# Attention loop of a two-layer kernel: weighted sum in two halves, pairs of maxima at four places of a step

## The edit

The weighted sum of a step is issued as two parts of 256 queries each (the same columns in total, twice as many matmuls). The first pair of maxima of a step stood ahead of the scores and the second behind them; now a pair stands at one of four places: ahead of the scores, between the two pairs of scores, behind them, or between the halves of the weighted sum. Pair m is put at m x 237 / 395 steps, and the fraction picks the place. Three steps in a row have their pairs at places (0, 3), (1, 3) and (2), and this repeats 79 times in a batch. The number of pairs in each step is as before. The order on VectorE and ScalarE is unchanged.

```diff
@@ -98,12 +98,29 @@
 FILLED = GROUPS * KC - KC - 3
 
 
+PLACES = (0.1, 0.3, 0.5)
+
+
+def places():
+
+    found = {}
+    for m in range(MTILES):
+        at = m * FILLED / MTILES
+        found.setdefault((int(at), sum(at % 1 >= one for one in PLACES)), []).append(m)
+    return found
+
+
+MAXIMA_AT = places()
+
+
+def maxima_at(step, place):
+
+    return MAXIMA_AT.get((step, place), [])
+
+
 def tiles_of_step(step):
 
-    def upto_step(n):
-        return min(MTILES, -(-MTILES * n // FILLED))
-
-    return range(upto_step(step), upto_step(step + 1))
+    return [m for place in range(4) for m in maxima_at(step, place)]
 
 
 def early_banks(i, slot):
@@ -1658,16 +1675,19 @@
                         last = mm(score_banks(entry)[:, side, :], k1[rows, g, key], full[rows, :], start=True, stop=True)
                     last.then_inc(s["s_ps"], 1)
 
-                def weighted(step):
+                def weighted(step, part):
 
                     grp, kc = divmod(step, KC)
-                    pe.wait_ge(s["s_read"], s_entry(b, "pair", step, 1) + (1 + S_RING))
+                    some = slice(part * QB // 2, (part + 1) * QB // 2)
+                    if part == 0:
+                        pe.wait_ge(s["s_read"], s_entry(b, "pair", step, 1) + (1 + S_RING))
                     if kc == 0:
                         pe.wait_ge(s["osb1"], b * GROUPS + grp + 1)
                     for h in range(G):
-                        last = mm(banks[HB * h:HB * (h + 1), O_BANK, :], v1[:, kc, grp % KV, :], probs[step % PROBS_RING][:, h, :],
-                                  start=kc == 0, stop=kc == KC - 1, skip_group_check=True)
-                    last.then_inc(s["av"], 1)
+                        last = mm(banks[HB * h:HB * (h + 1), O_BANK, some], v1[:, kc, grp % KV, :], probs[step % PROBS_RING][:, h, some],
+                                  start=kc == 0 and part == 0, stop=kc == KC - 1, skip_group_check=True)
+                    if part == 1:
+                        last.then_inc(s["av"], 1)
 
                 def shift_rows(pu):
 
@@ -1723,15 +1743,20 @@
                 pe.wait_ge(s["xres"], (b + 1) * TILES + W)
                 for step in range(STEPS):
                     grp, kc = divmod(step, KC)
-                    tiles = tiles_of_step(step)
-                    for m in tiles[:1]:
+                    for m in maxima_at(step, 0):
                         maxima(m)
-                    for pair in range(2):
-                        scores(step, pair)
-                    for m in tiles[1:]:
+                    scores(step, 0)
+                    for m in maxima_at(step, 1):
+                        maxima(m)
+                    scores(step, 1)
+                    for m in maxima_at(step, 2):
                         maxima(m)
                     if step >= 1:
-                        weighted(step - 1)
+                        weighted(step - 1, 0)
+                    for m in maxima_at(step, 3):
+                        maxima(m)
+                    if step >= 1:
+                        weighted(step - 1, 1)
                     if kc in SHIFT_AT and grp + 1 < GROUPS:
                         shift_rows(2 * (grp + 1) + SHIFT_AT.index(kc))
                     if kc == OUT_AT and grp > 0:
@@ -1740,7 +1765,8 @@
                         turn(grp // KV - 1)
                     if kc == PROJ_AT and grp > 0 and grp % KV == 0:
                         project(grp // KV - 1)
-                weighted(STEPS - 1)
+                for part in range(2):
+                    weighted(STEPS - 1, part)
                 to_queries(GROUPS - 1)
                 turn(QT - 1)
                 project(QT - 1)
```

## The computation

```python
xn = _layernorm(x)
x = x + L0_attn(xn) + L0_ffn(xn)
xn = _layernorm(x)
x = x + L1_attn(xn) + L1_ffn(xn)

# L1_attn: B, N = 4, 2048; 16 heads, 4 key heads, head size 16
scores = jnp.einsum('bghnd,bhsd->bghns', q, k)
attn = jax.nn.softmax(scores / 4.0, axis=-1)
out = jnp.einsum('bghns,bhsd->bghnd', attn, v)
```

## Baseline

| | us |
|---|---|
| time before, median of 3 runs | 3941.07 (3935.58 to 3941.59) |
| the profiled execution's own time | 3942.52 |
| its span | 3940.6 |
| TensorE matmuls busy | 3570.1 (91%) |
| VectorE busy | 3180.1 (81%) |
| ScalarE busy | 2706.7 (69%) |
| GpSimd busy | 829.0 (21%) |
| column maxima on VectorE, L1064 (both stages) | 2569.6 |
| exponentials on ScalarE, L833 | 1961.7 |
| weighted sum on TensorE, L1668 | 1095.3 |
| maxima products on TensorE, L1500 (both stages) | 763.4 |
| scores on TensorE, L1658 | 693.0 |

### Profiler output for the unedited kernel

One profiled execution on the slowest core, in us unless ns is written; L12 is line 12 of the kernel. 1 busy time (PEld: TensorE's weight loads), 2 busy tenths in 40 slices (PEclk: granted clock), 3 DMA queues, 4 the chain that ended last, 5 costly groups with the idle time before them and its releaser, 6 DMA issues.

```text
span 3940.6 us, 74415 instructions
## 1 busy us (share of the span) xinstructions
PE 3570.1 (91%) x28810; PEld 1427.7 (36%) x28810; DVE 3180.1 (81%) x6057; ACT 2706.7 (69%) x3714; POOL 829.0 (21%) x1696
## 2 busy tenths in 40 slices
PE   6999998898899999989889999998988999998888
PEld 3565222222466522222256652222225664222222
DVE  3798989886389898988638989898853998988984
ACT  3444888888444488888844458888884445888887
POOL 5554000000355400000045530000004553000000
PEclk9999999999999999999999999999999999999999
DMA  1000000000000000000000000000000000000000
GB/s 49 15 15 23 1 12 1 12 6 1 13 15 14 23 1 12 1 12 6 1 14 15 14 22 1 12 1 12 6 1 16 14 14 17 1 12 1 12 6 6
DMA packets 43402, 42.33 MB, mean 11 GB/s; under 512 B 8112, under 2 KB 42800, under 8 KB 43056
## 3 DMA queue, kind: packets, MB, share of 16 engines
q1 hardware_dynamic: 43056, 37.57, 3.0%
HBM read 20.78 MB, written 16.78 MB: 10 GB/s over the span
## 4 chain that ended last, share of the span: by engine, by line
PE 65%; ACT 19%; DVE 9%; issue 4%; POOL 3%; ACTq 0%; POOLq 0%; DVEq 0%
PE bank L1668 17%; ACT am L833 15%; PE bank L1500 13%; DVE mx L1064 7%; PE bank L1658 5%; PE bank L1268 3%; PE bank L1420 3%; PE bank L1432 2%; PE bank L1410 2%; PE bank L1489 2%; PE bank L1320 2%; PE bank L1336 2%; PE bank L1340 2%; PE bank L1713 1%; PE bank L1255 1%
## 5 line engine op out<-in xcount | busy, mean ns | idle before, releaser
L1064 DVE TENSOR_REDUCE mx<-bank 128x1 f32<-128x512 f32 (+1 forms) x4096 | 2569.6, 684 | 185.6 <-PE bank L1500 174.0
L833 ACT ACTIVATE am<-bank 128x1024 f32<-128x1024 f32 x2048 | 1961.7, 1025 | 380.7 <-PE bank L1658 372.1
L1668 PE MATMUL bank<-am,v 128*32 128x512 f32 x8192 | 1095.3, 607 | 4.2 <-ACT am L833 2.3
L1500 PE MATMUL bank<-k,q 48*128 48x512 f16 (+1 forms) x6400 | 763.4, 306 | 138.6 <-DVE mx L1064 131.6
L1658 PE MATMUL bank<-q,k 50*128 50x512 f16 x4096 | 693.0, 380 | 113.1 <-ACT am L833 86.2
L1500 PEld LDWEIGHTS bank<-k,q 48*128 48x128 f16 x6400 | 243.8, 94 | 1074.9 <-DVE mx L1064 932.0
L589 POOL TENSOR_TENSOR qrows<-mmax,per_unit 128x8 f16<-128x8 f32 x128 | 29.6, 231 | 2237.1 <-DVE mmax L1072 2237.1
L1658 PEld LDWEIGHTS bank<-q,k 50*128 50x128 f16 x4096 | 199.2, 94 | 462.1 <-ACT am L833 356.8
L1668 PEld LDWEIGHTS bank<-am,v 128*32 128x32 f32 x8192 | 162.6, 108 | 297.8 <-issue 280.7
L655 ACT ACTIVATE am<-bank 128x512 f32<-128x512 f32 x128 | 69.5, 594 | 215.0 <-PE bank L1320 215.0
L492 POOL TENSOR_TENSOR am<-am,causal 128x512 f32<-128x512 f32 x128 | 159.8, 1271 | 235.2 <-ACT am L655 235.2
(11 more groups left out here) (179 smaller groups left out, 3691.1 us busy)
## 6 DMA issues: line engine op xcount, KB each, us to landing
xin<-in_L_attn_x_dram SPq DMA_DIRECT2D x64, 128.0 KB, 2.2
xres_dram<-xn2T SPq DMA_DIRECT2D x64, 128.0 KB, 1.7
yt<-xres_dram SPq DMA_DIRECT2D x16, 512.0 KB, 3.8
out_dram<-yt SPq DMA_DIRECT2D x16, 512.0 KB, 2.9
wqkv<-in_L_attn_W_qkv_dram SPq DMA_DIRECT2D x1, 768.0 KB, 5.6
wu<-in_L_ffn_Wu_dram SPq DMA_DIRECT2D x2, 256.0 KB, 4.8
wve<-in_L_ffn_Wv_dram SPq DMA_DIRECT2D x2, 256.0 KB, 5.2
woe<-in_L_ffn_Wo_dram SPq DMA_DIRECT2D x1, 512.0 KB, 5.4
```

What stands on the lines that cost most here:

```text
L833: a.activation(probs[step % PROBS_RING][:, 2 * pair:2 * pair + 2, :], score_banks(entry), ACT.Exp, scale=HD ** -0.5).then_inc(s["s_read"], 1)
L1064: v.reduce_max(mx[pu % MAX_RING][:, side, r:r + rows, column:column + 1] if rows == 1 else mx[pu % MAX_RING][:, side, r:r + rows, column], ...
L1500: last = mm(banks_of_sides[side][:, i * wide:(i + 1) * wide], q1[half, jj, at:at + P], k1[half, jj // 2, key:key + wide], start=True, stop ...
L1668: last = mm(banks[HB * h:HB * (h + 1), O_BANK, :], v1[:, kc, grp % KV, :], probs[step % PROBS_RING][:, h, :], start=kc == 0, stop=kc == KC ...
```

## Forecast, written ahead of the run

VectorE was taken as the nearest bound, made idle by TensorE's fixed order. Of at most 166 us returned, about half, 90 us, was kept after TensorE's switches (about 125 us, mostly in waits): likeliest 3850 us, range 3765 to 3965.

## On the chip

Faster: a run takes 1.2% less time than it did.

| | us |
|---|---|
| before, median | 3940.92 (3935.58 to 3941.59, 4 runs) |
| after, median | 3893.80 (3891.26 to 3898.03, 4 runs) |
| ratio | 0.9881, 95% interval [0.9869, 0.9893] |

What follows compares the result with a forecast made beforehand.

Steps and rivals of the forecast that it cites:

- even spacing returns time: Attention loop of layer 1: five maxima pairs spread over three steps let TensorE reach each in time, returning at most 166 us.
- The distances forecast: TensorE, attention loop: pairs spaced 1.1 to 1.3 us apart, while VectorE needs about 1.25 us for a pair.
- a pair inside a weighted sum costs 0.2 us, 632 times, about 125 us: TensorE: switching into a weighted sum adds about 0.10 us, and as an estimate as much coming out; about 125 us altogether.
- the halves could cost more than the waits hold (about 4020 us): Attention loop: halves cost 0.4 us a step instead of 0.2, TensorE becomes the bound, about 4020 us; slower had 0.18.
- VectorE would run nearly without gaps: Column maxima in the attention loop: VectorE's idle time, 0.18 us a step, would nearly vanish with the pairs spaced.
- about half of its 166 us of idle time would be kept: VectorE in the attention loop: at most 166 us over 4 x 237 steps could return, 90 us taken as kept.
- most of the price of the switches would fall into waits: TensorE: most of the 125 us falls into its waits, some 0.24 us a step; only part reaches the end.
- the bound that would remain: Attention loop, 600 to 900 us: VectorE is the nearest bound, its column maxima busy 256.8 us and waiting 21.6 us.

## Review

### Why the prediction was right in direction and range, and about twice too large in size

The prediction was 3850 us (a gain of about 90) in a range of 3765 to 3965, with 0.76 on faster. The kernel took 3893.8 us against 3940.9, 47 us less, of which about 40 are left at an equal granted clock.

A step of the attention loop has one or two pairs of maxima, each pair two score products that VectorE then reduces. TensorE works in a fixed order, so its time is its busy time and its idle time together. The orders that were run, from the kernel before to the new one, each with one thing more (us; the idle times are those ahead of these products; the kernel before took 3938.8 and 3938.6 us beside the three runs in the middle):

| order | time | TensorE busy | idle, maxima | idle, scores |
|---|---|---|---|---|
| kernel before | 3940.9 | 3570.1 | 138.6 | 113.1 |
| weighted sum in halves, nothing between them | 3944.6 | 3575.3 | 139.3 | 111.2 |
| also the second pair of a step between the halves | 4063.7 | 3689.9 | 138.9 | 111.8 |
| also the single pair of every third step behind its scores | 3938.9 | 3675.0 | 75.3 | 65.6 |
| also one pair between its step's scores: the full change | 3893.8 | 3673.8 | 26.7 | 64.1 |

**The main cause of the gain.** With the pairs spread over three steps TensorE no longer stands still for VectorE at its maxima products: this wait fell from 131.6 to 20.1 us. Its wait for the exponentials ahead of its scores fell too, from 86.2 to 13.7 us. In all, its idle time fell by 155 us (from 370.5 to 215.5 of the span) and its busy time rose by 104, mostly in the weighted sums; the difference is the 51 us between the two profiled executions.

That VectorE's hold-up was real time, and is so less in the new order, was shown by letting VectorE reduce half of the columns. This saved 100 us in the order of before (3938.8 to 3838.8) and 40 us in the new order (3893.8 to 3853.6), so the hold-up weighs 60 us less there. With a light VectorE the new order is itself 15 us slower (3853.6 against 3838.8). The gain of 45 us against these runs splits into the 60 and the 15; that the two add up to it is so by construction and proves nothing further.

**That even spacing returns time: right, and stricter than forecast.** The last two rows of the table give back 125 and 45 us, and without the last one, which puts one pair in five 0.28 us of TensorE later, no gain is left at all. The new places with an undivided weighted sum lost 54 us (3992.4 against 3938.8): there a pair and the next stand a single pair of score products apart, 0.22 us, and TensorE waited 203.7 us for VectorE. The distances forecast, 1.1 to 1.3 us of TensorE, were read a little too narrow: the products' times before give 1.0 to 1.4, and the starts in the new order lie 1.17 to 1.62 us apart, where VectorE needs 1.26 for a pair. What was not foreseen is that the single pair behind its scores would also shorten the wait for the exponentials, from 88.0 to 12.1 us; of the 125 us that it gives back, part is therefore not VectorE's.

**That a pair inside a weighted sum costs 0.2 us, 632 times, about 125 us: right.** The move between the halves cost 119 us, 0.19 us each, while TensorE's waits for VectorE stayed at 132.4 us. In the timeline a pair takes 0.32 us ahead of a half and 0.23 us ahead of scores, and two halves beside it take 1.14 us instead of 1.00. The Trainium skill, page TensorEngine Tiling (Array Packing), section Key Properties, says "Mode switching requires drain". The maxima products use 48 rows by 128 columns, the weighted sums 128 rows by 32 columns, and this trace agrees: about 0.09 us more ahead of a half and 0.14 us more behind the halves, where the products change to the other shape.

**That the halves could cost more than the waits hold (about 4020 us): did not happen.** The doubled count of matmuls costs 6 us (3944.6 against 3938.8, ratio 1.0015 [1.0005, 1.0025]): sixteen of 256 columns in a row take 1.00 us, as eight of 512 did.

**The steps that failed: that VectorE would run nearly without gaps, so that about half of its 166 us of idle time would be kept, and that most of the price of the switches would fall into waits.** VectorE did not run without gaps: its wait for TensorE fell only from 174.0 to 136.9 us. It was taken for the bound that would remain. But in the cycle of three steps without extra work the chain of waits after holds no piece of VectorE, only exponentials (1.95 us) and TensorE's matmuls. VectorE's 0.69 us left that chain, TensorE's own pieces grew in it from 3.92 to 4.54 us, and the cycle fell from 6.74 to 6.64 us. So most of the return was eaten by TensorE's own work. The forecast took only 76 us off its 166; TensorE's idle time did fall by 155, near to 166, but its busy time rose by 104.

The price of the switches did not fall into waits either. In the order that only moves pairs between the halves 119 us of it reached the end, against an estimate of 125, and TensorE's idle time ahead of maxima and scores stayed as it was (250.5 us with the halves alone, 250.7 with the move). The size of these waits was read rightly: 18.1 us ahead of maxima and 12.1 ahead of scores between 600 and 900 us of the kernel before, which is 0.24 us a step.

**What stays open.** The split of the 15 us is not settled: it mixes the switches with the place of the scores and with shorter waits, and about 4 of it go with the clock. Nor was an order tried that spaces the pairs evenly without a switch more.

### What to carry to other kernels

When three engines are each 80 to 90% busy in a loop, as here, the idle time of the nearest bound is no measure of what a new order returns. Ask what the other two add to the chain once its waits are gone, and write the two sides of the account apart: idle time returned, busy time added. How much an engine holds the others up can be measured by making its work lighter. Products that another engine must read out in order want even distances: one pair in five placed 0.3 us off lost the whole gain here. Splitting a group of matmuls was nearly free here (6 us), but putting a product of another shape of the array into the gap was not (119 us), so count such changes one by one.

### What the runs showed of the hardware

- Eight float32 matmuls of 512 columns in four strips of 32 partitions, and sixteen of 256 columns, both take 1.00 us to the next start; the number of weight loads doubles, from 8192 to 16384, and their busy time goes from 162.6 us before to 431.9 us with the halves alone, where the kernel takes only 6 us more, so they run beside the matmuls.
- Four changes between full-width and strip matmuls instead of two, in a step with a pair moved between the halves, show up as 0.19 us of the kernel's time for each pair moved (119 us for 632), though the columns are the same.
